# ScalarE writes the normalised rows of 25 of 32 tiles, the second sort is spread over 16 blocks, and 7 shared tiles stand ahead of the sorted blocks

### What does this kernel compute?

```python
x = _layernorm(x + self_attention(x))
x = _layernorm(x + cross_attention(x, ctx))
# feed-forward: one shared expert and the two best of eight routed ones
gates = sigmoid(x @ Wg)
vals, idx = top_k(gates, 2);  vals = vals / vals.sum(-1)
shared = silu(x @ Ws1) * (x @ Ws3) @ Ws2
routed = sum over the two experts e: vals[e] * (silu(x @ We1[e]) * (x @ We3[e]) @ We2[e])
x = _layernorm(x + (shared + routed) / 3)
```

### Which lines change?

The pipeline starts with 7 shared tiles in place of 10 and ends with 25 in place of 22. The second part's sort is cut in smaller pieces and placed at blocks 10 to 25, in place of 9 to 15; its Exp stays at block 9. The output groups become tiles 0 to 6, 7 to 17, 18 to 27 and 28 to 31. The last three are written by ScalarE as scale * x + shift, where shift is a new small VectorE operation of each group; VectorE writes only the first seven tiles.

```diff
-PLACED = 29
+PLACED = (29, 25)
-FRONT = 10
-RANKED = 13
+FRONT = 7
+RANKED = 18
-def second_expert(nc, then, r, h):
+def second_gate(nc, then, r, h):
     without_best(nc, then, r, h)
     largest_gate(nc, then, r, h, 1)
+def second_expert(nc, then, r, h):
     first_of_largest(nc, then, r, h, 1)
...
-def positions(nc, then, r, h):
+def first_positions(nc, then, r, h):
+    ranks_in_blocks(nc, then, r, h)
+    place(nc, then, r, h, 0)
+def second_positions(nc, then, r, h):
+    place(nc, then, r, h, 1)
     then(nc.vector.tensor_copy(h["pos"][:, :, :], h["pos_f"][:, :, :]))
...
-    LAST = [range(0, FRONT), range(FRONT, 23), range(23, 29), range(29, 32)]
+    LAST = [range(0, FRONT), range(FRONT, SPLIT[0]), range(SPLIT[0], 28), range(28, 32)]
...
-    X3_AT = [FRONT + ROUTED + 2 + t for t in range(FRONT)] + [N + 2 + t // 3 for t in range(13)]
-    X3_AT += [N + 7] * 3 + [N + 8] * 3 + [N + 10] * 3
+    X3_AT = [FRONT + ROUTED + 2 + t for t in range(FRONT)]
+    ROOT_AT = [N + 2, N + 6, N + 10]
...
             def z_root(n):
...
-                nc.vector.tensor_tensor(root, root, check, ALU.mult).then_inc(f["rstd"], 1)
+                nc.vector.tensor_tensor(root, root, check, ALU.mult).then_inc(f["newton"], 1)
+                dve.wait_ge(f["newton"], 5 * n)
+                nc.vector.scalar_tensor_tensor(out=z_shift[:, ts], in0=z_moments[:, ts, 0], scalar=-1.0, in1=root, op0=ALU.mult,
+                                               op1=ALU.mult).then_inc(f["rstd"], 1)
...
-            sorting = {RANKED - 4: (best_gate, best_expert), RANKED - 3: (second_expert,), RANKED - 2: (count_tokens,),
-                       RANKED - 1: (own_rank, gate_values), RANKED: (expert_blocks,), RANKED + 1: (positions,), RANKED + 2: (block_experts,)}
+            sorting = {RANKED - 8: (best_gate,), RANKED - 6: (best_expert,), RANKED - 5: (second_gate,), RANKED - 3: (second_expert,),
+                       RANKED - 2: (count_tokens,), RANKED - 1: (own_rank,), RANKED: (expert_blocks,), RANKED + 2: (first_positions,),
+                       RANKED + 3: (second_positions,), RANKED + 5: (gate_values,), RANKED + 7: (block_experts,)}
...
-                if n == RANKED - 4:
+                if n == RANKED - 9:
                     exp_logits(halves[1])
...
             actv.preload_act_table(ACT.Sqrt)
-            for ts in LAST[1:]:
-                actv.wait_ge(f["var"], ts.stop)
-                nc.scalar.activation(z_rstd[:, ts.start:ts.stop], z_moments[:, ts.start:ts.stop, 1], ACT.Sqrt,
-                                     bias=eps[:, 0:1]).then_inc(f["root"], 1)
+            for n, ts in enumerate(LAST):
+                if n:
+                    actv.wait_ge(f["var"], ts.stop)
+                    nc.scalar.activation(z_rstd[:, ts.start:ts.stop], z_moments[:, ts.start:ts.stop, 1], ACT.Sqrt,
+                                         bias=eps[:, 0:1]).then_inc(f["root"], 1)
+                    actv.wait_ge(f["rstd"], n + 1)
+                    for t in ts:
+                        nc.scalar.activation(total[:, t, :], total[:, t, :], ACT.Identity, bias=z_shift[:, t:t + 1],
+                                             scale=z_rstd[:, t:t + 1]).then_inc(f["x3"], 1)
```

More of the change, by code:

```diff
@@ L535, in expert_blocks, with ranks_in_blocks, place @@
                                         op0=ALU.mult, op1=ALU.add))
-def positions(nc, then, r, h):
+def ranks_in_blocks(nc, then, r, h):
+    then(nc.vector.tensor_tensor(h["rank"][:, :, :], h["rank"][:, :, :], over_keys(r["start"][:, :], h["size"]), ALU.add))
+def place(nc, then, r, h, k):
     n = h["size"]
[L541 to L545, removed]
+    then(nc.vector.tensor_tensor(r["place"][:, 0:n, :], h["pick" if k else "sel"][:, :, :],
+                                 h["rank"][:, :, :].rearrange("p e t -> p t e"), ALU.mult))
+    then(nc.vector.tensor_reduce(h["pos_f"][:, k, :], r["place"][:, 0:n, :], AX.X, ALU.add))
+def first_positions(nc, then, r, h):
[3 more added lines that the diff above has]
+    place(nc, then, r, h, 1)
     then(nc.vector.tensor_copy(h["pos"][:, :, :], h["pos_f"][:, :, :]))
@@ L786, in lasting_memory @@
     m.update({"z_stats": sb("ff_z_stats", [P, PAIRS, 6]), "z_moments": sb("ff_z_moments", [P, PAIRS, 2]),
-              "z_rstd": sb("ff_z_rstd", [P, PAIRS]), "z_check": sb("ff_z_check", [P, PAIRS]), "first_total": sb("ff_first_total", [P, D])})
+              "z_rstd": sb("ff_z_rstd", [P, PAIRS]), "z_check": sb("ff_z_check", [P, PAIRS]), "z_shift": sb("ff_z_shift", [P, PAIRS]), "first_total": sb("ff_first_total", [P, D])})
     return m
@@ L805, in cross_and_experts @@
         "v", "prob", "pt", "o_hilo", "t_hi", "t_lo", "top", "rsum", "yt", "x2t", "y_stats", "moments", "y_rstd", "w_raw"))
-    gated, hidden, ht, z_stats, z_moments, z_rstd, z_check = (m[n] for n in (
-        "gated", "hidden", "ht", "z_stats", "z_moments", "z_rstd", "z_check"))
+    gated, hidden, ht, z_stats, z_moments, z_rstd, z_check, z_shift = (m[n] for n in (
+        "gated", "hidden", "ht", "z_stats", "z_moments", "z_rstd", "z_check", "z_shift"))
     back = fm["back"]
@@ L1368, in body @@
                 if i == FIRST_SORT:
-                    sort(0, second_expert, count_tokens)
+                    sort(0, second_gate, second_expert, count_tokens)
                 if i == FIRST_SORT + 1:
-                    sort(0, positions)
+                    sort(0, first_positions, second_positions)
                 softmax_in(i, 0)
@@ L1437, in z_root @@
                 nc.vector.reciprocal(root, root).then_inc(f["newton"], 1)
-                dve.wait_ge(f["newton"], 4 * n - 3)
+                dve.wait_ge(f["newton"], 5 * n - 4)
                 nc.vector.tensor_tensor(check, root, root, ALU.mult).then_inc(f["newton"], 1)
-                dve.wait_ge(f["newton"], 4 * n - 2)
+                dve.wait_ge(f["newton"], 5 * n - 3)
                 nc.vector.scalar_tensor_tensor(out=check, in0=z_moments[:, ts, 1], scalar=EPS, in1=check, op0=ALU.add,
                                                op1=ALU.mult).then_inc(f["newton"], 1)
-                dve.wait_ge(f["newton"], 4 * n - 1)
+                dve.wait_ge(f["newton"], 5 * n - 2)
                 nc.vector.tensor_scalar(check, check, -0.5, 1.5, ALU.mult, ALU.add).then_inc(f["newton"], 1)
-                dve.wait_ge(f["newton"], 4 * n)
-                nc.vector.tensor_tensor(root, root, check, ALU.mult).then_inc(f["rstd"], 1)
+                dve.wait_ge(f["newton"], 5 * n - 1)
+                nc.vector.tensor_tensor(root, root, check, ALU.mult).then_inc(f["newton"], 1)
+                dve.wait_ge(f["newton"], 5 * n)
+                nc.vector.scalar_tensor_tensor(out=z_shift[:, ts], in0=z_moments[:, ts, 0], scalar=-1.0, in1=root, op0=ALU.mult,
+                                               op1=ALU.mult).then_inc(f["rstd"], 1)
             def x3(t):
[L1449 to L1452, removed]
+                dve.wait_ge(f["rstd"], 1)
                 nc.vector.scalar_tensor_tensor(out=total[:, t, :], in0=summed(t), scalar=z_moments[:, t, 0:1],
@@ L1503, in _ @@
             x_low(1)
-            for n in range(max(X3_AT) + 1):
+            for n in range(ROOT_AT[-1] + 1):
                 if n < N:
@@ L1515, in _ @@
                 if n in sorting:
-                    if n == RANKED - 4:
+                    if n == RANKED - 8:
                         dve.wait_ge(halves[1]["l_exp"], 1)
@@ L1526, in _ @@
                         z_statistics(u)
-                for u in range(PAIRS):
-                    if X3_AT[u] == n:
-                        x3(u)
+                if n in X3_AT:
+                    x3(X3_AT.index(n))
+                if n in ROOT_AT:
+                    z_root(ROOT_AT.index(n) + 1)
         @block.scalar
@@ L1736, in _ @@
                 if i == FIRST_SORT + 1:
-                    pool.wait_ge(halves[0]["gates"], PLACED)
+                    pool.wait_ge(halves[0]["gates"], PLACED[0])
                     pool.wait_ge(halves[0]["cleared"], 16)
@@ L1747, in _ @@
             y_scale(15)
-            pool.wait_ge(halves[1]["gates"], PLACED)
+            pool.wait_ge(halves[1]["gates"], PLACED[1])
             pool.wait_ge(halves[1]["cleared"], 16)
```

### What does the profiler show before the change?

One profiled execution on the slowest core, in us unless ns is written; L12 is line 12 of the kernel. 1 busy time (PEld: TensorE's weight loads), 2 busy tenths in 40 slices (PEclk: granted clock), 3 DMA queues, 4 the chain that ended last, 5 costly groups with the idle time before them and its releaser, 6 DMA issues.

```text
span 686.3 us, 25727 instructions
## 1 busy us (share of the span) xinstructions
PE 640.5 (93%) x10344; PEld 545.1 (79%) x10344; DVE 542.9 (79%) x1406; ACT 414.7 (60%) x978; POOL 314.9 (46%) x320
## 2 busy tenths in 40 slices
PE   6999999999899999999999999998979999999990
PEld 3777777778799999999999988997857777777870
DVE  7899999974698877887797999876585555787887
ACT  3677776652666666666666665666556555565650
POOL 4457666534443224332222214777317601774671
PEclk9999999997999999999999999999999999999995
DMA  8222121000400000000000000111513362333133
GB/s 264 85 64 64 47 64 53 4 2 26 109 11 26 25 26 25 26 3 10 11 10 11 10 11 18 36 33 37 156 42 91 101 165 55 84 84 89 52 93 100
DMA packets 52066, 38.10 MB, mean 56 GB/s; under 512 B 3952, under 2 KB 48496, under 8 KB 51952
## 3 DMA queue, kind: packets, MB, share of 16 engines
q1 hardware_dynamic: 47856, 28.07, 14.3%
q0 software_dynamic: 4096, 8.40, 4.2%
HBM read 19.94 MB, written 16.52 MB: 53 GB/s over the span
## 4 chain that ended last, share of the span: by engine, by line
PE 80%; DVE 15%; ACT 2%; issue 2%; ACTq 0%; POOL 0%; DVEq 0%; POOLq 0%
PE banks L1180 5%; PE banks L1029 5%; PE banks L1002 5%; PE banks L170 5%; PE banks L1003 4%; PE banks L1004 4%; PE banks L226 4%; PE banks L1039 3%; PE banks L1161 3%; PE banks L1050 3%; PE banks L1159 3%; PE banks L147 3%; PE banks L1160 3%; PE banks L1181 3%; PE banks L1170 3%; DVE ca_top L1276 3%
## 5 line engine op out<-in xcount | busy, mean ns | idle before, releaser
L1686 POOL TENSOR_TENSOR ca_prob<-ca_prob,ca_rsum 128x1024 f32<-128x1024 f32 x32 | 60.9, 1904 | 162.8 <-DVE ca_rsum L1288 162.8
L322 POOL TENSOR_TENSOR sa_prob<-sa_logit,sa_top 128x512 f32<-128x512 f32 x64 | 65.4, 1043 | 57.2 <-DVE sa_top L270 54.2
L1710 POOL DMA_INDIRECT ff_back<-y_sorted,rt_pos x64 | 61.1, 954 | 63.0 <-DMA y_sorted<-ff_rows 44.1
L1392 DVE TENSOR_TENSOR ff_hidden<-ff_gated,banks 128x256 f32<-128x256 f32 x110 | 46.2, 420 | 48.4 <-ACT ff_gated L1619 47.5
L561 POOL DMA_INDIRECT x_sorted<-act,rt_pos x64 | 62.1, 971 | 42.2 <-DVE rt_pos L546 24.0
L1002 PE MATMUL banks<-ca_t_hi,ca_wqk 128*128 128x256 f32 x256 | 78.1, 305 | 3.5 <-issue 2.0
L1003 PE MATMUL banks<-ca_t_hi,ca_wqk 128*128 128x256 f32 x256 | 73.4, 287 | 0.0
L1004 PE MATMUL banks<-ca_t_lo,ca_wqk 128*128 128x256 f32 x256 | 73.2, 286 | 0.0
L1180 PEld LDWEIGHTS banks<-w,ff_ht 128*128 128x128 f32 x220 | 32.8, 188 | 41.0 <-issue 32.6
L1556 ACT ACTIVATE ca_o<-banks 128x512 fp32r<-128x512 f32 x64 | 34.8, 595 | 50.6 <-PE banks L1050 50.6
L1619 ACT ACTIVATE ff_gated<-banks 128x256 f32<-128x256 f32 x110 | 42.2, 384 | 32.9 <-PE banks L1161 32.8
(11 more groups left out here) (222 smaller groups left out, 1959.1 us busy)
## 6 DMA issues: line engine op xcount, KB each, us to landing
x_sorted<-zeros SPq DMA_DIRECT2D x9, 512.0 KB, 3.0
ff_rows<-x_sorted SPq DMA_DIRECT2D x8, 512.0 KB, 6.1
y_sorted<-ff_rows SPq DMA_DIRECT2D x8, 512.0 KB, 3.3
ca_cn<-in_ctx SPq DMA_DIRECT2D x16, 128.0 KB, 2.2
ca_w_raw<-in_L_ffn_We SPq DMA_DIRECT2D x16, 128.0 KB, 2.2
w<-in_L_ffn_We SPq DMA_DIRECT2D x2, 512.0 KB, 5.3
x_sorted<-act,rt_pos POOLq DMA_INDIRECT x64, 2.2
ff_back<-y_sorted,rt_pos POOLq DMA_INDIRECT x64, 2.6
```

What stands on the lines that cost most here:

```text
L322: nc.gpsimd.tensor_tensor(heads(prob[:, i % 2, part]), heads(logit[:, i % 2, part]), over_keys(top[:, i % 2, hs]), ALU.subtract).then_inc( ...
L1392: nc.vector.tensor_tensor(hidden[:, n % 2, :], gated[:, n % 2, :], ps_u[n % 2][:, FF:2 * FF], ALU.mult).then_inc(f["mul"], 1)
L1686: nc.gpsimd.tensor_tensor(heads(prob[:, p, :]), heads(prob[:, p, :]), over_keys(rsum[:, p, :]), ALU.mult).then_inc(s["norm"], 1)
L1710: nc.gpsimd.indirect_dma_start(back[half][:, kth, t, :], None, h["y"], bass.IndirectOffsetOnAxis(h["pos"][:, kth, t:t + 1], 0)).then_inc(h ...
```

### How fast was the old version?

| what | value |
|---|---|
| time, median of 3 (lowest to highest) | 687.96 us (687.85 to 688.5) |
| the profiled execution's own time | 688.02 us |
| its span | 686.3 us |
| busy share: PE, PEld, DVE, ACT, POOL | 93%, 79%, 79%, 60%, 46% |
| chain that ended last: PE, DVE, ACT | 80%, 15%, 2% |
| expert pipeline, 523 to 547 us: next block's down-products start after | 1.60 us, most often |
| 500 to 510 us: PE, DVE busy of 10 us | 7.55, 9.25 |
| 675 to 680 us: PE, DVE, ACT busy of 5 us | 0.00, 4.76, 0.17 |
| ACT copies 128x128 out of PSUM (ca_t_hi, L1613), mean of 110 | 277 ns |
| ACT table load (498.1 us, L1619) | 1283 ns |

### Faster or slower?

Run time went up by 0.58%.

The changed kernel takes 692.47 us (median of 4, 690.75 to 692.71) beside 688.04 us for the kernel before on the same chip: a ratio of 1.0058, 95% interval 1.0041 to 1.0075. It is slower by 0.58%. Timed once more on another chip it gave 1.0064 (1.0049 to 1.0080).

The account below looks back on a forecast made before the run. The prediction took three places on the path to the end to move: the expert pipeline's head, the sort and the end. 688.0 + 3.1 - 2.6 + 0.7 - 3.5 = 685.7 us, range 683.0 to 688.2.

Parts of the forecast that it names:

- The wait at the head: Expert pipeline's head: with seven shared tiles block 7 is a sorted one and TensorE waits for x_first, plus 3.1 us.
- The sort: Blocks 10 to 18: 5.3 us are lost to busy VectorE; smaller pieces give back half, minus 2.6 us.
- The three more shared tiles in the last stretch: Where VectorE adds gathered rows at one tile a block, three more shared tiles stand: plus 0.7 us.
- The end: After the last product: normalised tiles leave VectorE, groups go in turns; 10.7 us in place of 14.2, minus 3.5 us.
- the turns of the two engines: At the end, groups alternate: root on ScalarE, Newton step on VectorE, six small operations at 0.2 us.
- The strongest way to the slower side: Full x_first wait, sort still stalling, ScalarE's tiles starting 0.28 us apart: 690 us; chance of slower by over 0.2%: 0.09.

### Why was the prediction wrong?

**The main cause.** The kernel became 0.58% slower because, with seven shared tiles ahead of the sorted blocks, TensorE must turn the first sorted block before its rows are back from DRAM. The turn stands 2.7 us idle for the load (2.2 us in a second profile), and from block 5 to block 9 (each counted from the start of its first up-product) 13.1 us and 11.3 us pass in the two profiles where the kernel before takes 7.3 us. With ten shared tiles put back alone, the time fell to 0.9994 (0.9984 to 1.0004) of the kernel before. The change had added 0.58 to 0.64%, so the whole of it came back.

**The wait at the head: right in kind and size, one term left out.** The prediction read from the load's issue and landing that the seventh block would wait, and gave it 3.1 us; the profile has 3.2 us more between blocks 5 and 6 (2.5 in the second). What it left out is what follows. TensorE's granted clock, 1.00 there before, averages 0.60 from 490 to 495 us, where it was at times on the 1.2 GHz level, and blocks 6 to 9 take 8.0 us (7.0 in the second profile) in place of 5.4. The head cost 5.8 and 4.1 us in the two profiles, not 3.1, and the prediction had no term for the clock. The Trainium skill's page "TensorE: Matmul & The Clock Gate", section "What's actually happening", says that "the default state is throttled, and activity releases the throttle"; the trace agrees, the granted clock falling from 1.00 to 0.60 and the same product going from 0.40 to 0.63 us behind the idle time. Filling the wait with 24 useless transposes kept the clock up in one of two profiles (5.6 us for the blocks), but the kernel was no faster beside the changed one, 692.46 against 691.37 us. That the longer blocks follow the idle time is thus seen in the traces; that the clock alone costs time that can be won back isn't shown.

**The sort: right in kind, a little too large.** Spreading it was put at minus 2.6 us. Blocks 10 to 18 take 2.4 us less, 15.7 in place of 18.15, but the sort now reaches block 26, and blocks 18 to 26 take 0.7 us more: minus 1.7 us over the whole of it. Alone, on the kernel before, it gave a ratio of 0.9981 (0.9971 to 0.9990), minus 1.3 us in time, for minus 2.4 us between blocks 10 and 26 of one profile.

**The three more shared tiles in the last stretch: wrong in sign, small.** Forecast was plus 0.7 us for the shared tiles that stand where VectorE adds gathered rows. From block 26 to the last block the changed kernel takes 1.6 us less. With the new end and ten shared tiles first that stretch takes 135.98 us, and 135.32 and 135.49 in the two profiles of the changed kernel: no cost of the three tiles is seen. With the sort alone changed it takes 136.69 us; that kernel still writes ten normalised tiles inside the pipeline and not seven, which is a likely reason for the other 0.7 us. There is one profile of each, so differences of this size are not sure.

**The end: the step that failed most.** The prediction took ScalarE's tiles as 0.2 us apart, "below the 277 ns length since starts overlap", and got minus 3.5 us. They are 478 ns long and 0.386 us apart. At 0.2 us each, 25 tiles are 5.0 us; the three groups took 4.34, 3.95 and 1.65 us, 9.9 us in all. From the first addition of gathered rows after the last product's result (671.14 us) to the end of the last write 15.1 us pass, where the prediction had 10.7 and the kernel before takes 14.2. Less the 4.9 us too much they would be 10.2, so the turns of the two engines were priced about right, and the spacing of the tiles is the term that failed: at the forecast spacing, minus 3.5 us; as measured, plus 1.1 us from the last block's up-product to the end.

The 277 ns were of a copy out of PSUM that reads no column; the new write reads both scale and bias from a column and its rows from SBUF. Two other rows of the changed kernel's trace point to the columns. An Exp of 112 elements a partition, from SBUF and with constants, takes 0.30 us, close to the copy of 128. The root of the last group, which reads one column (eps), takes nearly as long for 4 elements:

```profile
502.25 0.30 ACT L1592 ACTIVATE rt_gate<-rt_gate 128x112 f32<-128x112 f32 x1
...
683.08 0.28 ACT L1699 ACTIVATE ff_z_rstd<-ff_z_moments,eps 128x4 f32<-128x4 f32 x1
```

A tile costs more than VectorE's 0.263 us, and as the next group's root stands behind the tiles on ScalarE, VectorE idles 6.8 us there. With VectorE writing all tiles again the last stretch is 2.0 us shorter and the ratio to the kernel before 1.0033, 0.25 to 0.31% below the changed kernel's. The Trainium skill, page "ScalarE: Activation LUTs", section "What ACT_TABLE_LOAD costs", has an activation with constants at 186 ns plus 0.833 ns an element, each column operand adding about 93 ns, and neighbours overlapping by about 93 ns. For 128 elements and two such operands an estimate by it is 479 ns and 386 ns apart, and the trace agrees with both. No run here took one operand away.

Put together, the time came out 6.8 us above the forecast of 685.7. The terms were plus 3.1, minus 2.6, plus 0.7 and minus 3.5. The profile has plus 5.8, minus 1.7, minus 1.6 and plus 1.1, and 0.9 us less ahead of block 5, where nothing was changed. So of the miss 4.6 us lie at the end and 2.7 us (1.0 in the second profile) at the head. The strongest way to the slower side was named as the paid wait together with a sort that still stalls the pipeline and ScalarE tiles 0.28 us apart. The wait came, and the tiles, slower still; the stall of the sort did not.

### What carries over to other kernels?

Before moving work to an engine, take the duration of the very form of the instruction, with its operands, and count the spacing on that engine against the one that it leaves; a nearby instruction of the same size was off by almost a factor of two. Before moving a consumer earlier, lay the producer's landing beside it, and count a clock that falls behind the wait as a term of its own. When work is spread over more blocks, count up to the block where it now ends. Here the spread sort was the part that by itself made the kernel faster (0.9981), and it was hidden under the other two.

### What did the runs show of the hardware?

- Idle times of 2.7 us in TensorE's work (2.5 and 2.2 us in two other profiles with the same wait, and 2.1 us behind 24 transposes) each stood ahead of a stretch partly on the lower clock level (granted clock 0.60 to 0.77 over 5 us), and blocks 6 to 9 took 8.0, 6.9, 7.0 and 7.1 us in place of 5.4. Behind 24 transposes and 0.97 us of idle time the clock stayed at 1.00, and they took 5.6 us.
- An activation over 128x128 with scale and bias as columns is 478 ns long on ScalarE and repeats after 386 ns. VectorE's form of the same write is 345 ns long (median) and repeats after 263 ns.
- The load of x_first, 448 KB, reached the waiting turn 3.4 to 4.7 us after its issue in five executions with seven shared tiles first, with and without transposes. Its issue came 16.1 to 16.4 us after the first up-product of block 0 in all five, while TensorE reached the wait 0.9 us earlier in the two in which its granted clock had been 1.00 between 470 and 475 us: the wait behind such a load moves by a microsecond and more from one execution to the next.
